# Seven feed-forward groups issued between the batches of the normalization stage

### Which function is being tuned?

```python
x = L0_attn_h_t                                   # (8, 2048, 1024), float32
xn = layernorm(x)
x = x + attn(xn) + ffn(xn)

# attn: low-rank projections of xn to 32 columns (c_q, c_kv) and a rotary part of 32 (k_r),
#       8 heads of 128 + 32 columns, softmax over 2048 keys, output projection
# ffn:
scores = (xn @ router_w.T + router_b) / temp
gates = sinkhorn(scores, iters=3)                 # over experts and over tokens
g = relu(einsum('btd,edf->btef', x, wg))          # 8 experts, FF = 2048
p = einsum('btd,edf->btef', x, wp)
all_out = einsum('btef,efd->bted', g * p, wo)     # then the two best experts, weighted
```

### Which lines change?

The group is made a function, `emit_gp_group`. After the transposes of the router scores of each batch, up to two groups of the first token block and expert 0 are issued, as far as their 512 tokens are in `xnT`: one after batch 0 (`ft` 0, `tt2` 0), two after each of the batches 1, 2 and 3, seven in all, up to `ft` 3, `tt2` 0. These use the PSUM banks 6 and 7, and each waits for the product of the one before. `do_ffn_tb` skips the groups already issued; the gate steps are still popped once for every `ft`. The text of the Relu and the product is the same.

```diff
+            def emit_gp_group(tb, e, ft, tt2, fill=False):
+                if (tb, e, ft, tt2) in gp_emitted:
+                    return
+                gp_emitted.add((tb, e, ft, tt2))
+                emit_wgp(tb, e, ft)
...
+                if fill:
+                    gb, pbk = 6, 7
+                    w.wait("tensor", "vS", max(tok.get("fill_prev_v", 0),
+                                               tok.get(("bc_v", 6), 0),
+                                               tok.get(("bc_v", 7), 0),
+                                               tok[("trev_v", (tt2 * 4 + 3) * 8 + 7)]))
+                    w.wait("tensor", "sS", tok.get("fill_prev_s", 0))
+                else:
+                    par = rot_state["n"] % 2
+                    gb, pbk = 2 * par, 2 * par + 1
...
                 tok[("rtr_t", tn)] = w.tok("tS")
+                for _ in range(2):
+                    k = fill_state["k"]
+                    ft_f, tt2_f = k // (TB // 512), k % (TB // 512)
+                    if ft_f >= 16 or tt2_f > B or NTB < 2:
+                        break
+                    emit_gp_group(0, 0, ft_f, tt2_f, fill=True)
+                    fill_state["k"] += 1
...
             def do_ffn_tb(tb, filler=None):
...
                     for ft in range(16):
-                        emit_wgp(tb, e, ft)
...
                         for tt2 in range(TB // 512):
...
+                            emit_gp_group(tb, e, ft, tt2)
                         if filler:
                             filler.pop(0)()
```

More of the change, by code:

```diff
@@ L174, in walk, with emit_wgp @@
             tok = {}
+            wg_uses = {0: 0, 1: 0, 2: 0}
+            wp_uses = {0: 0, 1: 0, 2: 0}
+            wgp_ci = {"i": 0}
+            wgp_emitted = set()
+            def emit_wgp(tb_, e_, ft_):
+                if (tb_, e_, ft_) in wgp_emitted:
+                    return
+                wgp_emitted.add((tb_, e_, ft_))
+                gs = wgp_ci["i"] % 3
+                wgp_ci["i"] += 1
+                w.wait("gpsimd", "tS", tok.get(("wg_slot_prev", gs)))
+                w.do("gpsimd", lambda q, e2=e_, ft2=ft_, gs2=gs: q.dma_start(
+                    out=S["wgbuf"].ap()[:, gs2, :, :],
+                    in_=dw["wg"][e2, :, :].rearrange("(c p) f -> p c f", p=128)
+                        [:, :, ft2 * 128:(ft2 + 1) * 128]),
+                    inc="wg%d" % gs, k=16)
+                wg_uses[gs] += 1
+                w.wait("gpsimd", "tS", tok.get(("wp_slot_prev", gs)))
+                w.do("gpsimd", lambda q, e2=e_, ft2=ft_, gs2=gs: q.dma_start(
+                    out=S["wpbuf"].ap()[:, gs2, :, :],
+                    in_=dw["wp"][e2, :, :].rearrange("(c p) f -> p c f", p=128)
+                        [:, :, ft2 * 128:(ft2 + 1) * 128]),
+                    inc="wp%d" % gs, k=16)
+                wp_uses[gs] += 1
+                tok[("wgp_slot_of", tb_, e_, ft_)] = (gs, wg_uses[gs], wp_uses[gs])
@@ new lines, in walk @@
+            wo_uses = {s: 0 for s in range(8)}
+            gp_emitted = set()
+            gp_state = {"gp": 0}
+            rot_state = {"n": 0}
+            def emit_gp_group(tb, e, ft, tt2, fill=False):
+                if (tb, e, ft, tt2) in gp_emitted:
+                    return
+                gp_emitted.add((tb, e, ft, tt2))
+                emit_wgp(tb, e, ft)
+                gs, wgu, wpu = tok[("wgp_slot_of", tb, e, ft)]
+                gp_count = gp_state["gp"]
+                if fill:
[8 more added lines that the diff above has]
+                    gb, pbk = 2 * par, 2 * par + 1
+                    first2 = rot_state["n"] - rot_state.get("tb0", 0) < 2
+                    rot_state["last_first2"] = first2
+                    needv = max(tok.get(("h_v", gp_count - 2), 0),
+                                tok.get(("sttb", gb), 0),
+                                tok.get(("sttb", pbk), 0),
+                                tok.get("psum_vfree", 0) if first2 else 0)
+                    w.wait("tensor", "vS", needv)
+                    w.wait("tensor", "sS", max(tok.get(("relu_s", gp_count - 2), 0),
+                                               tok.get("psum_sfree", 0) if first2 else 0))
+                    rot_state["n"] += 1
+                w.wait("tensor", "wg%d" % gs, 16 * wgu)
+                for c in range(8):
+                    w.do("tensor", lambda t, c_=c, tb_=tb, tt2_=tt2, gs_=gs, b_=gb: t.matmul(
+                        bank(b_)[:, :], S["wgbuf"].ap()[:, gs_, c_, :],
+                        S["xnT"].ap()[:, c_, tb_ * TB + tt2_ * 512: tb_ * TB + (tt2_ + 1) * 512],
+                        start=(c_ == 0), stop=(c_ == 7)),
+                        inc="tS" if c == 7 else None)
+                tok[("g_t", gp_count)] = w.tok("tS")
+                w.wait("tensor", "wp%d" % gs, 16 * wpu)
+                for c in range(8):
+                    w.do("tensor", lambda t, c_=c, tb_=tb, tt2_=tt2, gs_=gs, b_=pbk: t.matmul(
+                        bank(b_)[:, :], S["wpbuf"].ap()[:, gs_, c_, :],
+                        S["xnT"].ap()[:, c_, tb_ * TB + tt2_ * 512: tb_ * TB + (tt2_ + 1) * 512],
+                        start=(c_ == 0), stop=(c_ == 7)),
+                        inc="tS" if c == 7 else None)
+                tok[("p_t", gp_count)] = w.tok("tS")
+                if tt2 == TB // 512 - 1:
+                    tok[("wg_slot_prev", gs)] = tok[("g_t", gp_count)]
+                    tok[("wp_slot_prev", gs)] = tok[("p_t", gp_count)]
+                w.wait("scalar", "tS", tok[("g_t", gp_count)])
+                w.wait("scalar", "vS", tok.get(("h_v", gp_count - 2), 0))
+                w.do("scalar", lambda s, b_=gb, sl_=gp_count % 2: s.activation(
+                    out=Ebuf[:, sl_, :], in_=bank(b_)[:, :], func=AF.Relu), inc="sS")
+                tok[("relu_s", gp_count)] = w.tok("sS")
+                w.wait("vector", "sS", tok[("relu_s", gp_count)])
+                w.wait("vector", "tS", tok[("p_t", gp_count)])
+                if not fill and tok.get("area_a_tfree") and rot_state.get("last_first2"):
+                    w.wait("vector", "tS", tok["area_a_tfree"])
+                w.do("vector", lambda v, b_=pbk, sl_=gp_count % 2, ft_=ft, tt2_=tt2, tb_=tb: v.tensor_tensor(
+                    hbuf[:, ft_, tt2_ * 512:(tt2_ + 1) * 512],
+                    Ebuf[:, sl_, :], bank(b_)[:, :], ALU.mult), inc="vS")
+                tok[("h_v", gp_count)] = w.tok("vS")
+                tok[("h_ft_v", tb, e, ft)] = w.tok("vS")
+                tok[("gpbank_v", pbk)] = w.tok("vS")
+                tok[("gpbank_s", gb)] = tok[("relu_s", gp_count)]
+                if fill:
+                    tok["fill_prev_v"] = w.tok("vS")
+                    tok["fill_prev_s"] = tok[("relu_s", gp_count)]
+                gp_state["gp"] = gp_count + 1
@@ L266, in walk @@
             gidx = 0
+            fill_state = {"k": 0}
             NB = NT // 4
@@ L510, in walk @@
             _gs(stepFin)
[L513 to L538, removed]
@@ L539, in walk @@
-            wo_uses = {s: 0 for s in range(8)}
             gp_state = {"gp": 0}
             def do_ffn_tb(tb, filler=None):
-                gp_count = gp_state["gp"]
-                tb_gp0 = gp_count
+                rot_state["tb0"] = rot_state["n"]
                 for e in range(E):
                     for ft in range(16):
-                        emit_wgp(tb, e, ft)
-                        gs, wgu, wpu = tok[("wgp_slot_of", tb, e, ft)]
                         for tt2 in range(TB // 512):
[L550 to L594, removed]
@@ L660, in do_ffn_tb @@
                     tok["bankfree_v"] = tok["stt_prev_v"]
-                gp_state["gp"] = gp_count
             tok["psum_vfree"] = tok["laev_last"]
```

### Where does the old version spend its time?

The page is one execution under the profiler, slowest core; times in us unless marked ns, Lnnn a source line. Parts: engine busy times, 40 slices in busy tenths (PEclk is TensorE's granted clock), DMA queues, the critical chain, the costliest instruction groups (busy, mean ns, idle before and its releaser), DMA issues.

```text
span 3943.9 us, 43699 instructions; the slowest of 8 cores (3907.5 to 3943.9 us)
## 1 busy us (share of the span) xinstructions
PE 3597.4 (91%) x15210; PEld 1464.0 (37%) x15210; DVE 829.9 (21%) x1274; ACT 743.7 (19%) x1211; POOL 729.1 (18%) x1038
## 2 busy tenths in 40 slices
PE   2599999999999999899989889999999999999998
PEld 1243444444444444222222222444444434444443
DVE  3321211212121211222222222212121211212121
ACT  2320101011010101244444443011010101011010
POOL 1022222222222222100000000122222222222221
PEclk8699999999999999788888889999999999999999
DMA  4178888787978878500000000497878888796877
GB/s 75 33 68 109 79 109 97 89 109 77 121 66 111 79 108 97 75 1 0 1 0 1 1 1 1 72 110 77 115 71 111 77 110 91 96 113 74 119 69 136
DMA packets 618344, 290.68 MB, mean 74 GB/s; under 512 B 547340, under 2 KB 547373, under 8 KB 618134
## 3 DMA queue, kind: packets, MB, share of 16 engines
q0 software_dynamic: 610624, 271.03, 59.0%
q1 hardware_dynamic: 7510, 16.86, 1.4%
HBM read 550.39 MB, written 8.39 MB: 142 GB/s over the span
## 4 chain that ended last, share of the span: by engine, by line
PE 84%; DVE 5%; DMA 5%; ACT 3%; issue 3%; POOL 0%; DVEq 0%; SPq 0%; ACTq 0%; POOLq 0%
PE psum L629 22%; PE psum L561 21%; PE psum L569 21%; PE psum L792 4%; PE psum L788 4%; DMA s_areaC<-wexp 4%; DVE s_resid L651 3%; PE psum L778 3%; PE psum L782 3%; PE psum L823 2%; PE psum L680 1%; ACT s_areaB L798 1%; PE psum L362 1%; ACT s_areaB L730 1%; ACT s_areaB L723 1%
## 5 line engine op out<-in xcount | busy, mean ns | idle before, releaser
L629 PE MATMUL psum<-s_areaC,s_areaA 128*128 128x512 bf16 x4096 | 941.0, 391 | 107.2 <-DVE s_resid L651 74.0
L561 PE MATMUL psum<-s_xnT,s_wgbuf 128*128 128x512 bf16 x4096 | 969.1, 379 | 20.5 <-DVE s_resid L651 16.4
L569 PE MATMUL psum<-s_xnT,s_wpbuf 128*128 128x512 bf16 x4096 | 967.6, 379 | 0.0
L580 ACT ACTIVATE s_areaB<-psum 128x512 bf16<-128x512 f32 x512 | 305.7, 597 | 2462.2 <-PE psum L561 2461.9
L525 POOL DMA_DIRECT2D s_wgbuf<-wg x256 | 225.2, 880 | 2292.3 <-PE psum L561 2221.2
L629 PEld LDWEIGHTS psum<-s_areaC,s_areaA 128*128 128x128 bf16 x4096 | 406.4, 100 | 639.1 <-issue 190.2
L587 DVE TENSOR_TENSOR s_areaA<-s_areaB,psum 128x512 bf16<-128x512 bf16 x512 | 352.1, 688 | 1353.2 <-PE psum L569 1347.3
L561 PEld LDWEIGHTS psum<-s_xnT,s_wgbuf 128*128 128x128 bf16 x4096 | 399.4, 98 | 507.7 <-issue 30.1
L569 PEld LDWEIGHTS psum<-s_xnT,s_wpbuf 128*128 128x128 bf16 x4096 | 400.8, 98 | 483.5 <-issue 0.4
L610 POOL DMA_DIRECT2D s_areaC<-wexp x512 | 273.1, 541 | 678.8 <-PE psum L629 677.0
L651 DVE SCALAR_TENSOR_TENSOR s_resid<-psum,s_w_tm,s_resid 128x512 f32<-128x512 f32 x256 | 192.1, 750 | 936.4 <-PE psum L629 912.3
(11 more groups left out here) (113 smaller groups left out, 707.4 us busy)
## 6 DMA issues: line engine op xcount, KB each, us to landing
s_areaC<-wexp POOLq DMA_DIRECT2D x512, 256.0 KB, 8.1
s_wgbuf<-wg POOLq DMA_DIRECT2D x256, 256.0 KB, 4.8
s_wpbuf<-wp POOLq DMA_DIRECT2D x256, 256.0 KB, 5.6
s_resid<-x SPq DMA_DIRECT2D x16, 512.0 KB, 3.9
y<-s_resid SPq DMA_DIRECT2D x1, 4096.0 KB, 13.7
y<-s_resid SPq DMA_DIRECT2D x2, 2048.0 KB, 7.0
s_areaC<-wo_attn POOLq DMA_DIRECT2D x1, 2048.0 KB, 17.7
s_wcat<-wdq POOLq DMA_DIRECT2D x1, 64.0 KB, 6.9
```

The lines of the kernel that those rows point to most:

```text
L561: w.do("tensor", lambda t, c_=c, tb_=tb, tt2_=tt2, gs_=gs, b_=gb: t.matmul(bank(b_)[:, :], S["wgbuf"].ap()[:, gs_, c_, :], S["xnT"].ap()[: ...
L569: w.do("tensor", lambda t, c_=c, tb_=tb, tt2_=tt2, gs_=gs, b_=pbk: t.matmul(bank(b_)[:, :], S["wpbuf"].ap()[:, gs_, c_, :], S["xnT"].ap()[ ...
L580: w.do("scalar", lambda s, b_=gb, sl_=gp_count % 2: s.activation(out=Ebuf[:, sl_, :], in_=bank(b_)[:, :], func=AF.Relu), inc="sS")
L629: w.do("tensor", lambda t, f_=f, dh_=dh, tt_=tt, bk_=bk, ws_=ws, tb_=tb: t.matmul(bank(bk_)[:, :], hbuf[:, f_, tt_ * 128:(tt_ + 1) * 128], ...
```

### How fast was the old version?

| | |
|---|---|
| time, median of 2 runs | 4490.6 us (4457.56 to 4523.65) |
| the profiled execution's own time | 3945.46 us |
| its span on the slowest core | 3943.9 us |
| TensorE matmul busy | 3597.4 us (91%) |
| VectorE busy | 829.9 us (21%) |
| ScalarE busy | 743.7 us (19%) |
| GpSimd busy | 729.1 us (18%) |
| chain that ended last | PE 84%, DVE 5%, DMA 5%, ACT 3%, issue 3% |
| TensorE busy, 80 to 100 us, granted clock | 6.38 us of 20.00, 0.50 |
| TensorE busy, 100 to 120 us, granted clock | 12.55 us of 20.00, 0.67 |
| TensorE busy, 200 to 240 us, granted clock | 40.00 us of 40.00, 1.00 |

### What did the forecast say?

TensorE was taken as the limit in the feed-forward layer, not in the first stage. 22.5 + 9.2 - 26.5, about 5 us, plus 5.7 us for gates made about 11 us, 13 us as timed: 4503 us, between 4430 and 4560.

### Faster or slower?

Slower: a run takes 1.2% more time than it did.

With the change the kernel takes 1.0122 times as long as before (95% interval 1.0063 to 1.0181): slower by a little over 1%, where 0.3% was forecast. Over all executions, the medians are 4133.87 us (10 executions, 3942.91 to 4523.65) before and 4150.08 us (11 executions, 3996.97 to 4485.43) after, so the 4490.6 us from which the forecast started was high in that range. The profiled execution after took 3995.14 us beside 3945.46 us; the mean span of the eight cores went from 3930.5 to 3974.4 us (the mean of the eight core spans of each profile), 43.9 us longer.

A forecast was written before the change was run, and what follows sets the result against it.

The forecast's parts named there:

- the 4490.6 us from which the forecast started: Timed runs of the kernel before; 4490.6/3945.46 scaled about 11 us in the trace to about 13 us.
- the stage that it looked at: First stage, router batches: TensorE idles 13.03 us between batches while VectorE and ScalarE make the statistics.
- the moved groups would not run beside the statistics: First stage: Relu and product precede the next batch's squares and sums; five groups between batches cost 22.5 us.
- What the feed-forward layer gives back: Feed-forward layer, TensorE the limit: seven groups of 16 matmuls, 3.8 us each, leave it, 26.5 us less.
- The exposed gate steps: First iteration: gate steps popped with no group between them; TensorE waits out ten operations and a table load, about 5.7 us.
- the forecast's 11 us: Whole change in the trace: net of moved groups about 5 us plus the gate steps, together about 11 us longer, 0.3%.
- The clock as the strongest way to a slower time: Moved groups at half clock speed: some 26 us more in the trace, about 4533 us; slower by over 2%: chance 0.04.

### Why was the prediction wrong?

The forecast was 13 us on the scale of its starting time, 0.3%; measured were 1.2%. Its direction and its account of the stage that it looked at held; a term that it did not have at all was the larger one.

**The main cause of the measured loss was missing.** The forecast let the feed-forward layer lose the moved matmuls and put any other change of it at nothing, without a reason. But the new function picks the PSUM bank pair by a counter that skips the moved groups. Seven is odd, so each later expert opens on banks 2 and 3, which VectorE frees after four accumulations of 0.84 us, instead of banks 0 and 1, freed after two. TensorE's wait there went from 1.17 to 2.88 us, 14 times (16.4 to 40.3 us in all), and on the eight cores 63 of 112 starts then found the clock at the lower level, with first eight matmuls of 3.16 to 3.57 instead of 1.89 us. With the pair picked by the token half and the moved groups kept, the kernel took 1.0041 of the time before instead of 1.0122; with the accumulation order changed to suit the shifted pairs, 1.0027; and the kernel before with the pairs swapped and nothing moved took 1.0107. Wait and clock are both shown: 14 x 1.71 = 23.9 us of waiting, and, by the first eight matmuls of the 14 starts, on the mean of the cores 38.2 us after against 26.4 us before, 11.8 us of clock. Together that is 35.7 of the 36.9 us by which the later experts got longer. The line that would have shown this was there: TensorE's idle time before the `wg` matmuls was put down to the accumulation with 16.4 of its 20.5 us, and the forecast used that row only for its busy time.

**That the moved groups would not run beside the statistics was right.** The forecast said that the Relu and the product stand in front of the next batch's squares and sums, and that each group between batches costs about 4.5 us, 22.5 us for five. The last score copy ended 23.9 us later (215.8 less 191.9 us, means of eight cores). TensorE's gap before the next transposes stayed at 13.66 us (13.03 before).

**What the feed-forward layer gives back was sized too high.** The forecast took a group as 16 times 0.237 us, the busy time by count, 3.8 us. At an expert start in the timeline before, an eight of matmuls begins at 377.73 us and the next at 379.46, 1.73 us later, since neighbouring matmuls overlap; a group is 3.45 us, and seven are 24.2 us, not 26.5.

**The exposed gate steps were right, and a little small.** Forecast: 5.7 us. Measured: TensorE is held 7.1 us between the last moved group and the next, and the eight matmuls behind it take 1.7 us more at the lower clock (3.59 against 1.89 us). From the first instruction to the eighth group's product the change costs 15.0 us, where the forecast's 11 us were for just that; what is left with the pair picked by the token half (1.0041) or with the accumulations reordered (1.0027) agrees with it (15.0/3930.5 = 0.4%).

**The clock as the strongest way to a slower time was looked for in the wrong place.** The forecast asked whether the moved groups would find the clock at half speed. Of the 56 (seven on each of eight cores) 8 did, each at 1.7 us more (on one core 5.31 us from its first to its last matmul, where the others took 3.63), 1.7 us on the mean core. It was mostly the expert starts, with 2.88 us of idle time before them, that did. That idling is the cause is shown by eight useless matmuls put into the wait: the useful ones behind them then took 1.89 us at all 56 starts of the four cores on which this was read. The feed-forward layers of these cores got back some 14.6 of 36.1 us; what that alone is worth in the kernel's time stays open, since a single execution of that kernel could be compared. The Trainium skill, in "TensorE: Matmul & The Clock Gate", section "HAM oscillation — how this bites in real kernels", describes a kernel whose TensorE waits at each tile for a transfer and so starts each tile at the half clock; the trace agrees in part, for a wait for VectorE: 0.53 was granted after 2.88 us of idling, but at 63 of 112 starts and not at each. In the same page's section "Loop structure matters more than you think", a result copied out by VectorE is said not to break the warmth while the next matmuls follow at once; the trace agrees with it at 1.17 us of waiting (no slow start in 112), and with 2.88 us of waiting for the same engine it no longer holds.

**The level of the forecast time was that of two executions.** It was worked out from 4490.6 us; the median of all ten executions of the same kernel is 4133.87 us, and that of the changed kernel 4150.08 us, so 4503 us and its range from 4430 us lay too high whatever the mechanism.

### What carries over to other kernels?

When work is taken out of a loop that rotates buffers by a running counter, ask where the counter stands at each later point: an odd number removed changes which buffer every following stage opens on, and the order in which another engine frees them decides what that costs. Filling one engine's idle time helps only if the fill's consumers do not stand ahead, in their own in-order streams, of the work that the engine is idle for. And of a row in the profile, read the idle time and its releaser as well as the busy time: it names the place where a small shift will be paid.

### What did the runs show of the hardware?

The same 2.88 us of idle time was followed by the lower clock in 63 of 112 starts and by the full clock in the others (in 55 of 112 in the kernel before with the two pairs swapped); 1.17 us never was (0 of 112 before, and none with the pair picked by the token half or with the accumulations reordered, where the wait was 1.17 us again). At the affected starts the first eight matmuls took 3.16 to 3.57 us, so that 1.71 us of added wait cost up to 1.71 + 1.68 = 3.4 us. Eight matmuls without use in the wait kept the clock up at all 56 starts of the four cores on which this was read.
